# Four-expert stages: the last expert's halves in PSUM banks 0 and 1, and GpSimd's weight subtractions ordered behind VectorE's roundings and behind the input's low part

## The diff under test

The last expert's two halves now go to banks 0 and 1, and the second half of the sums to bank 4 (expert 0's). The wait for expert 1's scaling before the last expert's first matmuls is gone, and VectorE scales expert 1 one step earlier, ahead of the last subtraction of a step. GpSimd waits for all eight of VectorE's roundings before its first seven subtractions, and for both halves of the input's low part before the next three.

```diff
-BANKS0 = (4, 5, 6, 5)
+BANKS0 = (4, 5, 6)
 def last_bank(m, part):
-    return (m.bank[BANKS0[-1]], m.bank[0])[part]
+    return m.bank[part]
 def sums_bank(m, part):
-    return (m.bank[7], m.bank[1])[part]
+    return (m.bank[7], m.bank[4])[part]
@@ ffn0_tensor, second_layer
-        if first and e == E - 1:
-
-            t.wait_ge(sig["scaled"], run * (E - 1) + 2)
         ring = s % RING
         rows = [slice((n + k) * P, (n + k + 1) * P) for k in range(PAIR)]
-        parts = [(Y[e], slice(0, S))]
-        if e == E - 1:
+        if e < E - 1:
+            parts = [(Y[e], slice(0, S))]
+        else:
             parts = [(last_bank(m, part), slice(part * HALF, (part + 1) * HALF)) for part in range(HALVES)]
@@ ffn0_vector
         if s == 7:
             keep_row(1)
             scale_expert(0)
+            scale_expert(1)
         split_g(s)
     keep_row(2)
-    scale_expert(1)
     keep_row(3)
     scale_expert(2)
@@ GpSimd
             def second_low(s):
                 if s == -2:
+
+                    g.wait_ge(w1_high, 8)
                     for i in range(7):
                         low1(0, i)
                 if s == -1:
+
+                    g.wait_ge(sigs["ffn0"]["xl"], 2 * HALVES)
                     low1(0, 7)
                     low1(1, 0)
                     low1(1, 1)
```

## The program it belongs to

```python
x = x + 0.5 * _L0_ffn_ref(_layernorm(x), ...)   # router MLP, top 2 of 4 experts, H = 512
x = x + _L0_attn_ref(_layernorm(x), ...)        # 16 heads of 8, causal
x = x + 0.5 * _L0_ffn_ref(_layernorm(x), ...)   # the same weights again
x = x + 0.5 * _L1_ffn_ref(_layernorm(x), ...)   # top 2 of 16 experts, H = 256
x = x + _L1_attn_ref(_layernorm(x), ...)        # one head of 128, rotary
x = x + 0.5 * _L1_ffn_ref(_layernorm(x), ...)

# inside _L0_ffn_ref
rh = gelu(x @ rW1 + rb1); router_probs = softmax(rh @ rW2 + rb2)
for e in range(E):
    xi = x * token_mask[..., e:e + 1]
    h = gelu(xi @ We1[e] + be1[e])
    yo = h @ We2[e] + be2[e]
    out = out + yo * combine_w[..., e:e + 1]
```

## The kernel as it stood

| what | value |
| --- | --- |
| time, median of 3 runs | 311.25 us (299.53 to 311.96) |
| the profiled execution's own time | 301.65 us |
| its span, slowest core | 299.9 us (cores from 293.1) |
| busy: TensorE, VectorE, ScalarE, GpSimd | 91%, 69%, 60%, 23% of the span |
| chain that ended last: TensorE, VectorE, issue, ScalarE, GpSimd | 67%, 20%, 5%, 4%, 2% |
| stages as the trace has them | four experts to 47 us, attention to 117, four experts to 159, 16 experts to 220, attention to 239, 16 experts to 300 |
| granted TensorE clock, 122.8 to 128.1 us (start of the second four-expert run) | 0.50 of full speed |
| granted TensorE clock, 39.6 to 42.4 us (end of the first one) | 0.50 of full speed |

### Its profile

The page is one execution under the profiler, slowest core; times in us unless marked ns, Lnnn a source line. Parts: engine busy times, 40 slices in busy tenths (PEclk is TensorE's granted clock), DMA queues, the critical chain, the costliest instruction groups (busy, mean ns, idle before and its releaser), DMA issues.

```text
span 299.9 us, 4003 instructions; the slowest of 8 cores (293.1 to 299.9 us)
## 1 busy us (share of the span) xinstructions
PE 271.7 (91%) x1494; PEld 210.0 (70%) x1494; DVE 207.2 (69%) x389; ACT 180.9 (60%) x288; POOL 69.8 (23%) x81
## 2 busy tenths in 40 slices
PE   6899977989999969799978999999889999899995
PEld 5686665666666547587666867888676978688874
DVE  3379657598566586357657539979956774798894
ACT  3699911656566746488801797785432649778742
POOL 5035413056232493453431100000011020000000
PEclk9599979799999998599979799999999999999999
DMA  5999200000000000000000000000000000000001
GB/s 152 223 310 288 89 1 2 0 1 0 2 2 0 2 0 0 0 3 0 1 0 2 0 0 2 0 0 0 3 0 0 2 0 0 2 1 0 0 3 35
DMA packets 3540, 8.46 MB, mean 28 GB/s; under 512 B 576, under 2 KB 1856, under 8 KB 3264
## 3 DMA queue, kind: packets, MB, share of 16 engines
q1 hardware_dynamic: 3520, 8.20, 9.7%
HBM read 7.93 MB, written 0.26 MB: 27 GB/s over the span
## 4 chain that ended last, share of the span: by engine, by line
PE 67%; DVE 20%; issue 5%; ACT 4%; POOL 2%; DMA 1%; ACTq 0%; POOLq 0%
PE psum L190 8%; PE psum L187 8%; PE psum L193 8%; DVE ffn_gl L704 4%; PE psum L902 4%; PE psum L937 3%; PE psum L459 3%; DVE high_L_w L1636 3%; PE psum L455 2%; PE psum L958 2%; PE psum L301 2%; PE psum L456 2%; PE psum L213 2%; PE psum L305 2%; PE psum L302 2%
## 5 line engine op out<-in xcount | busy, mean ns | idle before, releaser
L510 ACT ACTIVATE ffn_g<-psum,small_s 128x512 f32<-128x512 f32 x64 | 42.5, 686 | 11.1 <-PE psum L193 10.8
L699 DVE TENSOR_TENSOR ffn_g<-ffn_g,psum 128x1024 f32<-128x1024 f32 x32 | 38.9, 1216 | 13.6 <-PE psum L213 13.4
L517 ACT ACTIVATE ffn_gh<-ffn_g 128x1024 fp32r<-128x1024 f32 x32 | 33.4, 1057 | 17.3 <-DVE ffn_g L699 17.2
L704 DVE TENSOR_TENSOR ffn_gl<-ffn_g,ffn_gh 128x1024 fp32r<-128x1024 f32 (+1 forms) x34 | 39.1, 1156 | 4.5 <-ACT ffn_gh L517 4.5
L190 PE MATMUL psum<-xTh,kept_L_w_low 128*128 128x512 f32 x96 | 39.7, 413 | 0.6 <-DVE kept_L_w_low L1566 0.6
L1105 DVE TENSOR_REDUCE neg_max<-psum 128x2 f32<-128x1024 f32 (+3 forms) x32 | 25.0, 819 | 9.2 <-PE psum L908 9.0
L1048 ACT ACTIVATE probs_pT<-psum 128x512 f32<-128x512 f32 (+1 forms) x48 | 23.2, 528 | 12.6 <-PE psum L937 10.5
L637 DVE TENSOR_TENSOR ffn_gl<-ffn_g,ffn_gh 128x1024 fp32r<-128x1024 f32 x16 | 19.6, 1228 | 14.9 <-ACT ffn_gh L382 14.8
L144 POOL TENSOR_TENSOR ln_rstd<-ln_ve,neg_half 128x2 f32<-128x2 f32 x12 | 8.7, 723 | 86.5 <-DVE ln_ve L100 86.5
L167 ACT ACTIVATE xTh<-psum 128x256 fp32r<-128x256 f32 x12 | 4.5, 383 | 39.6 <-PE psum L157 39.6
L187 PE MATMUL psum<-xTh,high_L_w 128*128 128x512 f32 x64 | 26.1, 408 | 0.9 <-ACT xTh L167 0.9
(11 more groups left out here) (215 smaller groups left out, 577.8 us busy)
## 6 DMA issues: line engine op xcount, KB each, us to landing
kept_L_w_raw<-in_L_w SPq DMA_DIRECT2D x2, 2048.0 KB, 17.1
kept_L_w_raw<-in_L_w SPq DMA_DIRECT2D x8, 256.0 KB, 8.4
cos_sin<-in_cos_sin SPq DMA_DIRECT2D x1, 512.0 KB, 20.4
kept_L_proj_raw<-in_L_proj SPq DMA_DIRECT2D x1, 320.0 KB, 20.2
X_s<-in_X SPq DMA_DIRECT2D x1, 256.0 KB, 3.3
kept_L_qkvo_raw<-in_L_qkvo SPq DMA_DIRECT2D x1, 256.0 KB, 8.7
out<-X_s SPq DMA_DIRECT2D x2, 128.0 KB, 1.8
kept_L_router_raw<-in_L_router SPq DMA_DIRECT2D x1, 128.0 KB, 5.5
```

Of the source, the lines that this page charges most:

```text
L510: a.activation(m.g[e % G_RING][:, k, :], H[n % HBANKS], ACT.Gelu, bias=w.b1[:, n:n + 1]).then_inc(sig["g_done"], 1)
L517: a.activation(m.gh[e % RING][:, :, :], m.g[e % G_RING][:, :, :], ACT.Copy).then_inc(sig["gh"], 1)
L699: v.tensor_tensor(g, g, row.rearrange("p (o s) -> p o s", o=1).to_broadcast([P, PAIR, S]), ALU.mult).then_inc(sig["scaled"], 1)
L704: v.tensor_tensor(m.gl[e % G_RING][:, :, cols], m.g[e % G_RING][:, :, cols], f32(m.gh[e % RING][:, :, cols]), ALU.subtract).then_inc(sig[" ...
```

## A guess before measuring

TensorE was taken to bound the four-expert stages (91% busy), except at their ends and start, where waits on VectorE or GpSimd end last. Terms 7.2 + 2.2 + 1.9 + 0.8 = 12.1 us off 301.65 gave 289.5 us, range 285 to 299.5.

## Timing with the edit

Change in run time: -3.9%.

The changed kernel takes 287.68 us (median of 10 runs, 286.49 to 301.46) against 299.5 us before (median of 10, 297.84 to 311.96); the ratio is 0.9609, 95% interval 0.9584 to 0.9633, so about 11.7 us less.

A forecast was written before the change was run, and what follows sets the result against it.

The forecast's parts named there:

- the ends: Ends of both four-expert stages: the last row is copied 3.6 us earlier at each, 7.2 us together.
- the end of the attention: VectorE's roundings end near 106 instead of 110.4, so TensorE's transposes start at once: 2.2 us.
- the half clock behind the norm: Start of the second run: shorter TensorE idle time may shorten the 5.3 us at half clock, estimated 0.8 us.
- The norm's scalings: Norm before the second run: two scalings take 0.60 us without GpSimd's subtractions instead of 2.50 us: 1.9 us.
- The reason given for the ends: Stage ends: banks 0 and 1 let the last expert's matmuls run while VectorE subtracts; expert 1's scaling fills a gap.
- The fear that GpSimd's later subtractions hold back the reciprocal root: Before the second run: they also slow its first steps; with longer half clock, about 303 us; slower given 0.03.

## Looking back

### Why the prediction was right, and where it was not

The forecast was 289.5 us between 285 and 299.5, faster; the kernel took 287.68 us, ratio 0.9609 (0.9584 to 0.9633), 11.7 us less than before, against a forecast sum of 12.1. That the two sums are so close is in part luck. Stage by stage, at the median, the ends gave 1.1 us less than forecast, and the end of the attention and the half clock behind the norm about 1.5 and 0.6 us more. The forecast also took its 12.1 us off one profiled execution of 301.65 us, where the median before was 299.5; off that it would have said 287.4.

The main cause is the removal of three waits of TensorE, each of which ended last in its stretch, with much of the half clock that followed them: GpSimd's subtractions no longer overlap VectorE's roundings, nor the norm's scalings, and TensorE no longer waits for VectorE's late scaling of expert 1. GpSimd's two waits alone gave 6.1 us (ratio 0.9795, 0.9760 to 0.9829); the rest comes at the two ends of the four-expert stages, where banks and VectorE's order without GpSimd's waits shortened the stretches by 2.7 and 3.4 us. Over all executions the undisturbed cores span 5.1 us less with GpSimd's waits alone, 5.7 with banks and VectorE's order alone, and 11.3 with both.

- Roundings beside subtractions, said to cost TensorE 2.2 us: right as a mechanism. Eight roundings took 8.60 us and now take 3.20, TensorE's transposes waited 2.27 us for VectorE and now wait 0.24 us for ScalarE's copy, the limit that the forecast named. With that wait of GpSimd taken out again, the roundings took 8.60 us once more, the transposes waited 2.26 us and the attention stage was 3.0 us longer. Only the size was low: from the first rounding to the norm the median fell from 16.70 to 13.05 us, 3.7 us. Two cores went from 15.34 to 13.05, the forecast wait of 2.3 us; on the other six the idle time was also followed by a stretch at half clock (on core 0 the mean granted clock from 108 to 116 us was 0.79 before), which the forecast left out. A slip of the forecast that no term rests on: it let the roundings end near 106, but eight of 418 ns from 101.8 end at 105.2. The Trainium skill, "SBUF — State Buffer", section "Who interferes with whom", says that VectorE in its two-port mode and GpSimd hold a shared pair of ports by turns, for a whole instruction. The trace agrees in its durations, as a rounding of 414 ns took 1,490 ns beside GpSimd's subtractions, seven of which took 9.73 us there and 8.67 us by themselves.
- The norm's scalings, forecast 1.9 us: right. Two of them took 2.50 us and now take 0.60; the way from the reciprocal root to the first matmul fell from 4.16 to 2.26 us on the median core. Taking that wait of GpSimd out brought 2.50 and 4.16 us back.
- Half clock at the start of the second run, forecast 0.8 us: right as a direction, too small. On core 0 the clock was 0.50 for 5.3 us before and 1.00 after; from the first matmul to the logits the median fell from 7.02 to 5.58 us, 1.4 us, and on the slowest core of the profile, core 0, by 2.4. Without the wait for the input's low part it was 7.17 us again. The forecast, which gave no working for its 0.8, had the stretch become shorter; on every undisturbed core it went away.
- The two ends, from the turn of the router's weights to the norm in the first run and from the logits to the norm in the second, forecast 3.6 us each because the last row would be copied that much earlier: the size held on core 0 (3.5 us at each), and the medians were 2.7 and 3.4 us. The forecast read one core, the slowest of its profile, on which the idle 2.76 us were followed by a stretch at half clock; on the four cores without it the first end gained only 19.0 - 16.9 = 2.1 us, while at the second end the gain went from 2.0 to 4.5 us.
- The reason given for the ends was incomplete. The prediction credited banks 0 and 1 with letting TensorE run on, and called VectorE's earlier scaling of expert 1 merely free. With expert 1's bank and the wait for its scaling left in place and only VectorE's order changed, TensorE waited 0.17 us and the kernel took 286.62 and 287.35 us; with only the banks changed it took 286.48 us. Each half is enough, and neither adds to the other: the banks can do what was forecast of them, but in this kernel they are not needed. The wait had two conditions, a bank shared with expert 1 and a scaling that VectorE did only behind its last subtraction; taking away either removes it. The prediction had noted that the scaling fits into a gap in which VectorE waits anyway, and did not draw the conclusion that this alone ends the wait.
- The fear that GpSimd's later subtractions hold back the reciprocal root came close and did not come true: they ended 0.22 to 0.24 us before the statistics were there. A giveback of another kind is there, off the path that sets the time: the three subtractions of GpSimd that now run beside the second run's first step stretch VectorE's subtraction from 1.23 to 1.76 us, and the next one takes 1.46, beside a smaller subtraction of GpSimd. TensorE is still in the first layer then, and the logits are on time.

The changed kernel, core 0, that stretch:

```profile
114.58 3.80 POOL L1564 TENSOR_TENSOR kept_L_w_low<-kept_L_w_raw,high_L_w 128x512 fp32r<-128x512 f32 x3 [1.98 <-ACT high_L_w L1559]
...
117.69 1.76 DVE L635 TENSOR_TENSOR ffn_gl<-ffn_g,ffn_gh 128x1024 fp32r<-128x1024 f32 x1 [3.20 <-ACT ffn_gh L380]
121.02 1.46 DVE L635 TENSOR_TENSOR ffn_gl<-ffn_g,ffn_gh 128x1024 fp32r<-128x1024 f32 x1 [1.56 <-ACT ffn_gh L380]
```

Open: with banks and order alone, and without the wait for the roundings, every execution had disturbed cores, so for these two there are stages and spans of single cores but no ratio of undisturbed times. That the half clock follows TensorE's idle time was shown by putting each wait back alone: before the roundings it came back on five of eight cores, in the norm on six of eight, at the two ends (GpSimd's waits alone) on three and on seven of eight, and with all waits gone no undisturbed core had it at these places. Why some cores keep the full clock behind the same wait stays open.

### What to carry to other kernels

Look in a profile for a small VectorE instruction with a minimum far below its median (418 against 1,490 ns here) and for the GpSimd instruction beside it; if VectorE's is one that the next stage waits for and GpSimd's result has slack, a wait that puts GpSimd behind gives back the difference, plus the clock that TensorE's idle time cost, and costs nothing as long as the slack lasts (0.24 us of it were left here). When a matmul waits for a scaling, ask also why the scaling is late: moving it into a gap of its engine may do as much as another bank. Count a gain on several cores, as stretches at half clock come and go from core to core.

### What the runs showed of the hardware that was not expected

- The half clock does not only shift with a wait, it can vanish: with the norm's way to the first matmul at 2.26 us instead of 4.16, no undisturbed core of the changed kernel took more than 5.62 us for the first matmuls, up to the logits, where before they took 5.58 to 8.25. The Trainium skill, "TensorE: Matmul & The Clock Gate", section "What's actually happening", describes the throttled clock as the default state that activity releases; core 0 agrees, with 0.50 (the 1.2 GHz level) behind a stretch in which TensorE was busy 1.20 of 3.80 us. Cores 1 and 7 had nearly the same stretch, busy 1.15 of 3.80 us, and stayed at 1.00.
- Half clock goes from core to core also where nothing was changed. At the attention's start the granted clock over the first 6 us was 0.80 and 0.82 on two undisturbed cores of the changed kernel and 1.00 on the other two, which is worth 1.2 to 1.4 us of one core's span.
- VectorE's scaling of the norm also takes longer beside a GpSimd instruction that only writes. At the first attention's norm, which the change leaves as it was, two scalings take 1.39 us instead of 0.60 beside a memset, on every core before, and on every undisturbed core after; here is the changed kernel, core 0:

```profile
47.58 1.32 POOL L1172 MEMSET att_v<- 128x1472 f32 x1
...
47.66 1.39 DVE L135 TENSOR_SCALAR xn<-X_s,ln_mv,ln_rstd 128x128 f32<-128x128 f32 x2 [0.33 <-POOL ln_rstd L144]
```
